# A graph layer's second logits: which instruction marks a group of gathered rows as landed

## The edit

The one-word mark is gone. For groups 2 on, the clear that follows the group's first gather raises `s_fetched`, and so marks the group two before as landed; it no longer raises `s_space`, whose counts are kept in `spaced`. Each clear still waits for the one before it. The wait for the last clear in front of a group's first gather is gone; the waits for landed rows, stored rows and TensorE stay in front of it. Two clears without a gather mark the last two groups.

```diff
+                    spaced = 0
                     for g in range(NGC + 2):
                         if g >= 2:
                             gather.wait(s_r[g % 2], 64 * (g // 2))
-                            gather.wait(s_fetched, g - 2)
-                            gather.wait(s_space, U * min(g, NGC))
-                            nc.gpsimd.memset(tick[:, g - 2:g - 1], 0).then_inc(s_fetched, 1)
                         if g < NGC:
                             old = g - RINGC // U
                             if old >= 0:
                                 gather.wait(s_xe[(old + OLDEST) % 4], 64 * ((old + OLDEST) // 4 + 1))
                                 gather.wait(s_pg, old + OLDEST + 1)
-                            for c in range(g * U, (g + 1) * U):
+                        for j in range(U if g < NGC else 1):
+                            if g < NGC:
+                                c = g * U + j
                                 gather.rows_of(rows[:, c % RINGC, :], xl_t, csrc[:, c:c + 1]).then_inc(s_r[g % 2], 16)
-                                gather.wait(s_space, c)
-                                gather.wait(s_fetched, g - 1)
+                            if g >= 2 and j == 0:
+                                gather.wait(s_space, spaced)
+                                gather.wait(s_fetched, g - 2 if g > NGC else 0)
+                                nc.gpsimd.memset(spacer[:], 0.0).then_inc(s_fetched, 1)
+                            else:
+                                gather.wait(s_space, spaced if j != 1 or g < 2 else 0)
+                                gather.wait(s_fetched, g - 1 if j == 1 else 0)
                                 nc.gpsimd.memset(spacer[:], 0.0).then_inc(s_space, 1)
+                                spaced += 1
```

## The program it belongs to

```python
# N = 3125 nodes, E = 50000 edges sorted by dst, 4 heads of 64
x = layernorm(x + layer0(x, src, dst))
x = x * rsqrt(mean(x**2) + eps) * rms_w @ W_down        # 256 wide
xl, xr = x @ Wl, x @ Wr
msg = xl[src] + xr[dst]
act = where(msg > 0, msg, 0.2 * msg)
e = einsum('ehd,hd->eh', act, att)                      # the second logits
alpha = segment_softmax(e, dst)
out = segment_sum(alpha * xl[src], dst) @ W_up          # then residual, layer norm
```

## The kernel as it stood

| | |
|---|---|
| median of three | 2396.53 us |
| profiled execution | 2395.17 us, span 2393.5 us |
| granted TensorE clock, mean | 0.965 |
| second logits stage, marks L1655 | 98, the first at 1406.8, the last at 2059.1 us |
| gathers L161 `acc<-xl_table,csrc` | 392, 1021 ns mean, 400.2 us busy |
| spare clears L1665, 1420 to 2010 us and around (300 of them) | 278 ns mean |
| GpSimd busy, 1500 to 1900 us | 77 to 79 us of every 100 |
| TensorE busy, 1500 to 1900 us | 67 to 70 us of every 100 |
| DMA share, 1500 to 1900 us | 0.66 to 0.69 |

### Profiler output for the unedited kernel

How to read it: one execution, slowest core, us unless ns; L and a number is a source line. 1 busy time by engine, 2 the same in 40 slices (tenths; PEclk the granted TensorE clock), 3 DMA queues, 4 the chain that set the end, 5 groups by cost and what they waited for, 6 DMA issues and landing times. The chain is left out here.

```text
span 2393.5 us, 54463 instructions
## 1 busy us (share of the span) xinstructions
PE 1816.5 (76%) x12059; PEld 1230.4 (51%) x12060; DVE 1566.8 (65%) x3762; ACT 842.8 (35%) x2911; POOL 1437.3 (60%) x2529
## 2 busy tenths in 40 slices
PE   4899999957777777777588956666766666566688
PEld 3555555425555555555367735445554455455543
DVE  6577777476666656566589935555555555788867
ACT  3100000236666666676467600000000000166666
POOL 1122222228888888888511168777777777487780
PEclk9999999979999999999889989999999999799999
DMA  8354444119989989999899747666666666888847
GB/s 333 92 113 103 111 104 111 61 64 324 322 310 327 319 313 322 311 325 320 272 303 312 237 134 193 192 182 191 198 183 192 189 183 191 215 304 315 307 170 264
DMA packets 254664, 539.24 MB, mean 225 GB/s; under 512 B 40302, under 2 KB 146423, under 8 KB 254511
## 3 DMA queue, kind: packets, MB, share of 16 engines
q0 software_dynamic: 87696, 275.50, 35.3%
q1 hardware_dynamic: 120910, 220.53, 27.4%
q10 hardware_dynamic: 45936, 41.83, 7.8%
HBM read 448.51 MB, written 102.18 MB: 230 GB/s over the span
## 5 line engine op out<-in xcount | busy, mean ns | idle before, releaser
L1253 ACT ACTIVATE wone<-onehot,w 128x64 f32<-128x64 f32 x1760 | 432.2, 334 | 216.7 <-DVE onehot L1299 206.9
L161 POOL DMA_INDIRECT acc<-xl_table,csrc x392 | 400.2, 1021 | 130.4 <-POOL tabs L1655 61.4
L1270 PE MATMUL banks<-w_sb,wone 128*64 128x256 f32 x2368 | 323.7, 398 | 118.3 <-DMA w_sb<-xp_table,isrc 71.5
L974 PE MATMUL banks<-w_sb,acc 128*128 128x512 f32 x736 | 342.1, 604 | 0.0
L161 POOL DMA_INDIRECT w_sb<-xp_table,isrc x296 | 299.4, 1011 | 52.6 <-POOL spacer L1243 40.3
L1742 PE MATMUL banks<-acc,ident 128*128 x880 | 226.6, 402 | 119.3 <-POOL tabs L1655 119.3
L1776 DVE SCALAR_TENSOR_TENSOR prod<-banks,att_relu 128x1024 f32<-128x1024 f32 x110 | 134.6, 1224 | 277.3 <-ACT w L1707 277.2
L1737 PE MATMUL banks<-acc,onehot_t 128*128 x880 | 230.5, 406 | 105.0 <-issue 77.5
L1295 DVE TENSOR_TENSOR acc<-banks,acc 128x512 f32 x440 | 304.0, 691 | 0.0
L1742 PEld LDWEIGHTS banks<-acc,ident 128*128 128x128 f32 x880 | 165.3, 195 | 175.6 <-issue 152.3
L1707 ACT ACTIVATE w<-banks 128x32 f32 (+1 forms) x110 | 21.7, 197 | 650.9 <-PE banks L1742 644.3
(11 more groups left out here) (335 smaller groups left out, 3017.9 us busy)
## 6 DMA issues: line engine op xcount, KB each, us to landing
edge_rows<-acc SPq DMA_DIRECT2D x440, 130.0 KB
rows<-edge_rows SPq DMA_DIRECT2D x55, 1040.0 KB, 4.9
lt_bc<-local_dst ACTq DMA_DIRECT2D x110, 128.0 KB, 3.5
lt<-local_dst ACTq DMA_DIRECT2D x110, 128.0 KB, 4.1
w<-acc SPq DMA_DIRECT2D x100, 128.0 KB, 3.8
x_table<-y POOLq DMA_DIRECT2D x25, 512.0 KB, 6.3
acc<-x_table SPq DMA_DIRECT2D x25, 512.0 KB, 3.5
low_bc<-src_low ACTq DMA_DIRECT2D x98, 128.0 KB, 4.1
```

The source lines that it names most:

```text
L161: return self.pool.indirect_dma_start(out, None, table, bass.IndirectOffsetOnAxis(ap=idx, axis=0), bounds_check=self.bound, oob_is_err=False)
L974: last = nc.tensor.matmul(psum[:, 2 * r + i], xT_all[:, u, k, :], w_sb[:, k, i * 512:(i + 1) * 512], start=(k == 0), stop=(k == KD - 1))
L1253: last = nc.scalar.activation(wone[:, s, j, h, :], onehot[:, s, j, :], ACT.Copy, scale=w9[:, bass.ds(g * U + j, 1), h:h + 1].rearrange("p ...
L1270: nc.tensor.matmul(psum[WN * a:WN * (a + 1), j, k * C:(k + 1) * C], wone[:, s, j, h, :], slots[r][:, j, h * C:(h + 1) * C], start=True, st ...
```

## Measured

New time over old: 0.9701, so faster.

The kernel takes 2325.93 us (median of eight, 2323.86 to 2327.08) against 2396.68 us before in the same runs: 70.75 us less. The ratio is 0.9701, 95% interval 0.969 to 0.9711. The profiled execution took 2323.46 us, its span is 2321.5 us.

The account below looks back on a forecast made before the run. The prediction took GpSimd to bound the second logits stage. Of 0.92 us in each of 96 groups, 88 us at most, it took 80 us after late TensorE rounds, denser traffic and the end: 2316 us, range 2303 to 2345.

Parts of the forecast that it names:

- GpSimd to set the pace of this stage: Second logits stage: GpSimd marks a landed group each 6.72 us, and TensorE waits 119.3 us for those marks.
- A group's first gather will follow the clear like the others: At the start of each group: the gather starts after a 0.17 us gap, making a group 5.80 us.
- A gain of 0.92 us a group, 88 us at most: Second logits stage: 0.92 us saved in each of 96 groups, 88 us at most.
- A clear takes 0.27 us: GpSimd's group: each of four rounds is 1.45 us, of 1.01 gather, 0.27 clear and 0.17 gap.
- 80 us: Whole kernel: the gain the prediction settled on, below its 88 us at most.
- About 8 us given back through late TensorE rounds and denser DMA traffic: Second logits stage: TensorE sometimes late, DMA share up from 0.67 to some 0.77, later mark costing at the end only.
- the 5.1 us that it took for a round: TensorE in the second logits stage: 3.1 us plus 2.0 for products on landed rows, under a group's 5.80 but close.
- The strongest way to the other side: Second logits stage: later marks delay stores and freed slots, each group waits about 1 us, 2402 us; slower had chance 0.03.

## Review

### Why the prediction was right, and where its sum was off

The main cause of the 70.75 us is shown: it is the wait that stood in front of a group's first gather for the clear before it. With that wait alone put back into the changed kernel, and the mark still given by a clear, the time is 2399.42 us, and the gain is gone: beside this wait the one-word mark cost nothing more. With the one-word mark put back alone, behind the gather, it is 2368.78 us against 2397.15, and 28 us of the gain stay. So the gain needs both: the wait out of the gather's way, and no new instruction that the next one waits for. A kernel with the word in front of the gather and only the wait for the clear taken out was not run.

- **The prediction took GpSimd to set the pace of this stage: right.** From the first gather's start to the last mark's end the stage took 664.2 us (1395.0 to 2059.2) and takes 592.4 us (1390.1 to 1982.5): 71.8 us less. TensorE still waits for marks after the change, 63.5 us where it waited 119.3.
- **A group's first gather will follow the clear like the others, the three waits left in front of it worked off under the previous gather: right.** The time from the clear's end to the group's first gather was 0.98 us on average over 96 groups, the mark in it, and is 0.16 us. That is 79 us. The waits that were left (landed rows, stored rows, TensorE) cost nothing that the timeline shows: the gap is never above 0.163 us.
- **Why a wait for the clear is so dear.** What was issued just before a gather started 0.71 us ahead of it, at the least, wherever that instruction had itself been held by a wait. Between the start of the mark and the gather it was 0.71 us in the 14 first such groups of the kernel before, which have no wait between the two:

```profile
1406.84 0.09 POOL L1655 MEMSET tabs<- 1x1 int32 x1
1407.55 1.01 POOL L161 DMA_INDIRECT acc<-xl_table,csrc  x1 [0.62 <-POOL tabs L1655]
```

It was 0.71 us again from the start of a held clear to the gather behind it, in the kernel with the word written behind the first gather (1709.49 to 1710.20). With two met waits between mark and gather, as in the later groups before the change, it was 0.87 us (1709.01 to 1709.88). In the kernel with the wait put back the gap after the clear is 0.82 us in the first 14 groups and 0.97 us later, where the same two waits are added: where issue cannot run ahead, a met wait costs some 0.08 us. Where nothing is held, these 0.71 us seem to pass under the gather and the clear in front, and only 0.16 us show. A wait for the newest clear, however short, brings them into the open.
- **A gain of 0.92 us a group, 88 us at most: mis-sized by 5 us.** The prediction took the mean distance of two marks before (6.72 us) less an undisturbed group after (5.80). The mean holds things that the change doesn't touch, among them 6.6 us idle in front of three second gathers that nothing in the profile explains (8.4 us after). What the change can take away is the gap, 79 us, and 4 us of idle time in front of the first clears: 83 us.
- **A clear takes 0.27 us: wrong for the marking ones, and the main reason why 80 us were not reached.** All clears together took 108.4 us and take 118.9. Some 7.4 us of this come from meetings with VectorE's one-hot compare (66 clears start during one, at 0.43 us each; before the change it was 18), 0.5 us from two clears more, and the rest from all others being 6 ns longer, which has no shown reason. Of the 66, 64 end 0.19 us after the compare. With the mark at the second clear 45 of 98 marks met the compare, at the second clear, and with the wait put back 3 of 98: the meeting goes with the mark and with the length of a group. The likely reason, argued and not tried by itself, is that all from a mark to VectorE's next compare follows the mark, and that a group now takes about as long, so that the compare comes round to the next marking clear. The Trainium skill (SBUF — State Buffer, section "Who interferes with whom") says that VectorE and GpSimd share a pair of SBUF ports, that a `tensor_scalar` can take it, and that the other engine is then fully blocked. Its section "A bandwidth-pool intuition that's wrong (but worth ruling out)" has a DMA of GpSimd's blocked until VectorE's end and about 115 ns more. The trace agrees that the clear waits for the compare; but it ends only 0.19 us behind it, less than the 0.27 us that a clear takes alone, so a part of those passes under the compare. In the two cases of 66 in which the clear starts less than 0.1 us behind the compare, it is the compare that runs long (0.58 and 0.65 us for 0.49) and the clear that takes 0.28 us.
- **About 8 us given back through late TensorE rounds and denser DMA traffic: not seen inside the stage.** Only the last mark waited for landed rows (3.06 us, 3.27 before), and the DMA share went from 0.66 to 0.69 up to 0.76 to 0.81. TensorE was also further from its limit than the prediction had it: the 5.1 us that it took for a round hold 1.05 us of idle time that are gone when rounds follow each other without waiting for a mark, at 3.65 us each. What is given back shows at the end. From the last mark's end to the next stage's first GpSimd instruction it was 7.28 us and is 9.45: TensorE's last rounds run at its own 3.65 us each, and the shorter groups don't shorten them. With the mark later by another gather and clear the stage took 593.8 us, nearly the same.
- **The strongest way to the other side, the later mark delaying stores and slots until each group waits about 1 us: did not happen.** No first gather of a group waited so in the kernel after.

The terms add up within 2 us: 79 and 4 off, 10.4 more in clears, 0.6 more in gathers, 1.8 more idle in front of three second gathers for no shown reason, 70.2 us against 71.8 measured in the stage. Of these 2.2 are lost at its end. So the mechanism was right, but the 8 us that the prediction took off came near for another reason than the one it gave: 12.6 us were given back, 2.2 of them at the end, where it looked for them, and 10.4 in longer clears, which it did not foresee. With the gain taken 5 us too high, that makes the 10 us between 80 and 70.75. The rest of the span changed by 2.4 us in sum; the first gather of this stage starts between 1390.1 and 1395.3 us in five profiles that don't differ in what lies ahead, so that is not put down to the change.

What exactly passes in the 0.71 us was not tried, and stays open. That it is bound to the issue of a gather and not to the waits themselves is argued from its equal size in two kernels.

### What to carry to other kernels

A wait for an instruction's own predecessor can cost more than the short time until that one ends, when the next instruction's start-up no longer passes under it: here 0.8 us in front of an indirect gather. Hang a signal on an instruction that has to run and to wait anyway, behind the expensive one, and leave in front of the expensive one only waits whose condition was met well before. When you price such a change, take the gap itself from the timeline, and not the mean period less an ideal one; then look at what the new period brings into step, as here a compare on VectorE and the clear that marks.

### What the runs showed of the hardware beyond that

A clear of 128x192 words by GpSimd takes 0.26 to 0.28 us alone and up to 0.55 us when it starts during VectorE's compare from bf16 to f32 (0.49 us). It wasn't lengthened by the reduction beside it (1.22 us): the clear at 1719.10 starts 0.27 us into one and takes 0.27 us, and the 101 clears of the kernel after that start during one take 0.28 us on average.

Three met waits in front of a gather cost nothing where they could be worked off under the gather before: 0.16 us of idle time, as with none. Behind an instruction that was itself held, two met waits cost 0.15 us (0.71 to 0.87 us before the change, 0.82 to 0.97 us with the wait put back).
